# Order of DMA issues in the projection behind the attention: gamma, beta and router weights behind two tiles of parked rows

## The chip, the cores and the metric

The kernel runs on one core of a Trainium2 chip. The core has five engines that work side by side, each with its own instruction stream: TensorE (PE, matrix products), VectorE (DVE), ScalarE (ACT), GpSimd (POOL) and SyncE (SP, which here issues nearly all transfers). They are ordered among each other by semaphores only. Transfers between the device memory (DRAM) and the on-chip memory are carried out by 16 DMA engines. The metric is the time of one execution of the whole program in microseconds (us) on the device, the median of several executions.

## The reference

The program is two layers of a graph transformer over 1250 nodes with 768 features. Layer 0 has a graph attention, a linear attention and a feed-forward part with 3 experts; layer 1 has a graph convolution, another linear attention, and then a transformer block with a mixture of 8 experts. Only this last block matters here:

```python
x = x + _attention(_layer_norm(x, ln1_g, ln1_b), qkv_w, qkv_b, proj_w, proj_b)
xn = _layer_norm(x, ln2_g, ln2_b).reshape(B * N, C)
moe_out = _moe_mlp(xn, gate_w, w1, b1, w2, b2).reshape(B, N, C)
return x + moe_out
```

`_attention` ends with `o @ proj_w + proj_b`. `_layer_norm` subtracts the mean of a row, multiplies by the inverse root of its variance, then multiplies by `ln2_g` (gamma) and adds `ln2_b` (beta). `_moe_mlp` begins with `logits = xn @ gate_w`, the router, whose weights are `gate_w` (768 x 8).

## The kernel before

The program is a row of stages, one after the other; between two stages all engines meet, since each stage is a block of its own whose end they all reach before the next begins. The stage that is changed is `att_proj`, a call of the function `stage_rows`: the projection behind the attention, the layer norm behind it, and the router's logits. Ahead of it stands `stage_attention`, behind it `stage_moe`, the expert stage.

The 1250 rows are worked on in 10 tiles (NT) of 125 rows (TT). The attention needed on-chip memory, so it wrote two tensors to DRAM at its start, "parked" them: `z_rows` (in the buffer `y_mem`), to which the projection is added, and `x_rows`, the running total, to which the result is added. `att_proj` brings both back, tile by tile, each with a semaphore of its own (`unparked[n][t]`).

Each transfer of rows is cut into two issues by `SPRAY`, of 112 and of 13 rows. A row of 768 float32 is 3072 bytes, so that a tile of one tensor has 336.0 + 39.0 = 375 KB.

SyncE issues, in this order (L351 to L366): six pieces of the projection's weights, the bias spread to all 125 rows, the parked rows of tiles 0 to 9 (per tile two issues for z and two for x, L357), the router weights (L359, one issue), and gamma and beta, spread to 125 rows each (L366, four issues, all on the semaphore `gb_loaded`). The lines L360 to L362 and L367 to L370 belong to other calls of the function. Then, per tile, it waits for the normalised rows, stores them to DRAM (L375), waits for the total and stores that (L379).

TensorE, step by step s = 0 to 11: `sum_up(s)`, the projection of tile s (L402, 24 matmuls); `turn_back(s-1)`, which turns the normalised rows of tile s-1 by six transposes (L413); `gates(s-2)`, the router's logits of tile s-2 (L422, 12 matmuls in the trace). It waits for `w_loaded` at the first tile, for the projection sums to be taken out of the bank two tiles earlier, and before `turn_back(t)` for the flat rows of tile t (`shifted`, set by L538). `gates(0)` waits for `gate_loaded`.

VectorE, step s: first `normalize(s-1)`, then `before(s)`, `add(s)`, the total, and `measure(s)`. In lines: L524 inverse of the deviation; L531 normalised rows into `flat[t % 3]`; L536 times gamma; L538 plus beta; L484 bias onto the z rows (waits for `unparked[0][s]`); L502 projection onto them, twice (waits for `sum_up(s)`); L562 total (waits for `unparked[1][s]`); L517 and L519 statistics. The waits for gamma and beta and for a store stand in `normalize`:

```python
if i == norms - 1 and t >= 3:
    dve.wait_ge(turned, t - 2)
    if y_dram is not None:
        dve.wait_ge(y_stored[t % 3], 32 * (t // 3))
...
if gamma_rows is not None:
    if t == 0:
        dve.wait_ge(gb_loaded, 64)
```

ScalarE takes the root of the variance (L442), copies the transposes out of the banks (L456), and copies the logits (L463). GpSimd has no work in this stage.

Of the kernel before, what the change touches and what calls it, by code (L numbers as in the profile page):

```python
# [19 lines left out]
NT = N // TT  # L20
# [45 lines left out]
SPRAY = ((0, 112), (112, TT))  # L66
# [210 lines left out]
def stage_rows(nc, g, name, rows, linear=None, turn=None, sigmoid=False, times=None, total=None, z_rows=None,  # L277
# [8 lines left out]
    with ExitStack() as c:  # L286
# [31 lines left out]
        unparked = [[g.sem(f"{name}_unparked{n}_{t}") for t in range(NT)] for n in range(len(parked))]  # L318
# [22 lines left out]
        with nc.Block() as block:  # L341
            @block.sync
            def _(sp):
                if linear is not None:
                    w_of, b_of = linear["w"], linear["bias"]
                    if linear.get("expert") is not None:
                        e = sp.value_load(linear["expert"], min_val=0, max_val=w_of.shape[0] - 1)
                        w_of, b_of = w_of[bass.ds(e, 1)].squeeze(0), b_of[bass.ds(e, 1)].squeeze(0)
                    w_v = w_of.rearrange("(k f) m -> f k m", f=P)
                    for k in range(kt):  # L350
                        sp.dma_start(w_sb[:, k], w_v[:, k]).then_inc(w_loaded[k], 16)  # L351
                    for p0, p1 in SPRAY:
                        sp.dma_start(bias_wide[p0:p1, :], b_of.rearrange("(o m) -> o m", o=1).partition_broadcast(p1 - p0)).then_inc(bias_loaded, 16)
                for t in range(NT):
                    for n, (to, rows_of) in enumerate(parked):
                        for p0, p1 in SPRAY:
                            sp.dma_start(to[p0:p1, t], rows_of[p0:p1, t]).then_inc(unparked[n][t], 16)  # L357
                if gate is not None:
                    sp.dma_start(wg[:, :, :], gate[0].rearrange("(k f) e -> f k e", f=P)).then_inc(gate_loaded, 16)  # L359
                if gamma is not None:  # L360
                    sp.dma_start(gb[:, 0], gamma.rearrange("(k p) -> p k", p=P), allow_slow_non_contiguous=True).then_inc(gb_loaded, 16)
                    sp.dma_start(gb[:, 1], beta.rearrange("(k p) -> p k", p=P), allow_slow_non_contiguous=True).then_inc(gb_loaded, 16)  # L362
                if gamma_rows is not None:
                    for i, part in enumerate((gamma_rows, beta_rows)):
                        for p0, p1 in SPRAY:
                            sp.dma_start(gb_rows[p0:p1, i], part.rearrange("(o m) -> o m", o=1).partition_broadcast(p1 - p0)).then_inc(gb_loaded, 16)  # L366
                if refill is not None:  # L367
                    for p0, p1 in SPRAY:
                        sp.dma_start(refill[0][p0:p1], refill[1][p0:p1]).then_inc(refilled, 16)
                    sp.wait_ge(refilled, 32)  # L370
                if y_dram is not None:
                    for t in range(NT):
                        sp.wait_ge(flat_ready, t + 1)
                        for p0, p1 in SPRAY:
                            sp.dma_start(y_dram[t * TT + p0:t * TT + p1, :], flat[p0:p1, t % 3]).then_inc(y_stored[t % 3], 16)  # L375
                        if total_out is not None:
                            sp.wait_ge(totalled, t + 1)
                            for p0, p1 in SPRAY:
                                sp.dma_start(total_out[t * TT + p0:t * TT + p1, :], total[p0:p1, t]).then_inc(total_stored, 16)  # L379
                    sp.wait_ge(gate_kept, NT)  # L380
                    sp.dma_start(gate[1], logit[:, :]).then_inc(gate_stored, 16)
                    for i in range(3):
                        sp.wait_ge(y_stored[i], 32 * ((NT - i + 2) // 3))
                    sp.wait_ge(gate_stored, 16)
                    if total_out is not None:
                        sp.wait_ge(total_stored, 32 * NT)
# [2136 lines left out]
```

## Time and profile before

| | us |
|---|---|
| median of 3 runs | 3240.58 (3238.79 to 3241.0) |
| the profiled execution | 3241.3 |
| its span, first to last instruction | 3239.2 |
| TensorE busy in the span | 2814.4 (87%) |
| VectorE busy | 1732.5 (53%) |
| ScalarE busy | 782.3 (24%) |

Busy time is the time in which an engine works on an instruction; a matrix product's end is modelled. In the trace, a line such as L402 is line 402 of the kernel below; `out<-in` gives the names of buffers, `x24` a count. What stands in square brackets behind an instruction is the idle time of its engine ahead of it and who ended it. `PEclk` is the TensorE clock that was granted, as a share of 2.4 GHz. The DMA share is the mean busy share of the 16 DMA engines; it can be a little over 1.

### The profile page before, as it was taken

What the parts mean: (1) busy time and instruction counts of PE and PEld (TensorE: products, weight loads), DVE (VectorE), ACT (ScalarE), POOL (GpSimd) and SP (SyncE); (2) the same over time, 40 slices, a digit from 0 to 9 for tenths busy, and PEclk for the clock granted to TensorE, in tenths of its full rate; (3) what the DMA queues carried; (4) which work ended last, traced back from release to release, by engine and by line L of the source; (5) the groups of instructions that cost most, each with busy time, mean ns of one, the idle gap of its engine ahead of it and who ended that gap; (6) DMA issues with size and microseconds to landing.
All of it is one profiled execution on the core that took longest, in us unless ns stands there. A gap on an engine that the chain in (4) does not pass through costs nothing. (4 is left out here: it accounts for less than half of the span.)

```text
span 3239.2 us, 33562 instructions
## 1 busy us (share of the span) xinstructions
PE 2814.4 (87%) x10948; PEld 1851.3 (57%) x10949; DVE 1732.5 (53%) x3011; ACT 782.3 (24%) x1372; POOL 94.7 (3%) x104
## 2 busy tenths in 40 slices
PE   6887699978888866899999969799999999775998
PEld 4555476654344343555677755467667667443665
DVE  7887477852999962800065556345345345154222
ACT  0112211100556531110011115232332332200211
POOL 0000000000000000000000000200000000000232
PEclk9999699989999977999999979799999999887999
DMA  2001222232122101000100010300000000336632
GB/s 52 0 0 36 73 56 58 68 92 53 51 59 55 47 8 34 34 1 0 33 21 27 16 35 1 114 15 23 19 5 23 19 5 9 106 108 233 170 81 47
DMA packets 96041, 152.98 MB, mean 47 GB/s; under 512 B 18891, under 2 KB 70323, under 8 KB 95317
## 3 DMA queue, kind: packets, MB, share of 16 engines
q1 hardware_dynamic: 89897, 133.40, 14.1%
q0 software_dynamic: 6048, 18.31, 2.6%
q8 instruction: 59, 0.97, 0.1%
q14 instruction: 37, 0.30, 0.0%
HBM read 121.80 MB, written 32.63 MB: 48 GB/s over the span
## 5 line engine op out<-in xcount | busy, mean ns | idle before, releaser
L912 PE MATMUL bank<-gat_ring,ft_one 125*128 125x418 f32 x720 | 279.4, 530 | 64.4 <-DVE gat_ring L862 64.4
L1873 PE MATMUL bank<-att_prob,att_v 125*128 125x418 f32 x720 | 306.1, 515 | 6.7 <-ACT att_raw L1924 6.7
L1974 DVE TENSOR_REDUCE att_top<-bank 125x1 f32<-125x418 f32 x360 | 201.2, 588 | 134.8 <-PE bank L1844 133.0
L912 PEld LDWEIGHTS bank<-gat_ring,ft_one 125*128 125x128 f32 x720 | 130.6, 191 | 211.2 <-DVE gat_ring L862 106.3
L1916 ACT ACTIVATE att_prob<-bank 125x418 f32<-125x418 f32 x360 | 160.7, 522 | 367.6 <-PE bank L1862 367.3
L260 PE MATMUL bank<-y_mem,hot_dst 125*125 x1125 | 215.7, 345 | 35.9 <-DVE y_mem L208 32.0
L260 PEld LDWEIGHTS bank<-y_mem,hot_dst 125*125 x1125 | 153.9, 137 | 96.8 <-issue 56.5
L208 DVE TENSOR_SCALAR y_mem<-node_ids,edge_cols 125x1250 f16 x375 | 203.2, 542 | 0.0
L1097 DVE CUSTOM_DVE_ANT_0 counts_T<-a_wide,no_edge 125x1250 bf16<-125x1250 f32 x120 | 174.9, 1458 | 31.8 <-DVE pair_max L1097 14.6
L825 ACT ACTIVATE gat_ring<-gat_ring,a_cols 125x1250 f32<-125x1250 f32 x120 | 159.3, 1335 | 126.5 <-DVE gat_ring L857 125.7
L857 DVE SCALAR_TENSOR_TENSOR gat_ring<-v_wide,a_shift,u_wide 125x1250 f32<-125x1250 f32 x120 | 180.1, 1502 | 9.5 <-DMA v_wide<-uv_rows_dram 9.5
L402 PE MATMUL bank<-mix_proj_w,o_T 128*125 128x384 f32 x480 | 161.3, 498 | 21.8 <-DMA mix_proj_w<-in_L_mix_w_proj_dram 17.7
L862 DVE SCALAR_TENSOR_TENSOR gat_ring<-gat_ring,counts_T 125x1250 f32<-125x1250 f32 x120 | 173.5, 1446 | 0.2 <-ACT gat_ring L825 0.2
L1844 PE MATMUL bank<-att_k_a,att_q_a 128*125 128x418 f32 x360 | 165.7, 505 | 8.0 <-DVE att_k_b L1958 3.5
L1861 PE MATMUL bank<-att_q_a,att_k_a 128*125 128x418 f32 x360 | 163.9, 455 | 5.6 <-DVE att_q_b L1982 5.6
L1830 PE MATMUL bank<-zn_T,att_w 128*128 128x416 f32 (+1 forms) x432 | 159.0, 519 | 6.7 <-DMA att_w<-in_L_ffn_qkv_w_dram 6.7
L1573 PE MATMUL bank<-mix_w,y_mem 128*125 128x256 f32 x720 | 159.7, 381 | 0.0
L1873 PEld LDWEIGHTS bank<-att_prob,att_v 125*128 125x128 f32 x720 | 134.1, 190 | 42.5 <-issue 31.5
L1041 PE MATMUL bank<-counts_T,y_mem 128*125 128x256 f32 x720 | 156.4, 379 | 0.0
L1041 PEld LDWEIGHTS bank<-counts_T,y_mem 128*125 128x125 f32 x720 | 135.2, 188 | 21.8 <-issue 1.9
L1573 PEld LDWEIGHTS bank<-mix_w,y_mem 128*125 128x125 f32 x720 | 134.6, 189 | 21.3 <-issue 1.9
L402 PEld LDWEIGHTS bank<-mix_proj_w,o_T 128*125 128x125 f32 x480 | 91.9, 193 | 88.2 <-DMA mix_proj_w<-in_L_mix_w_proj_dram 18.4
(390 smaller groups left out, 3959.9 us busy)
## 6 DMA issues: line engine op xcount, KB each, us to landing
moe_w<-in_L_ffn_w_dram SPq DMA_DIRECT2D x16, 1152.0 KB, 14.3
counts_T<-in_L_mix_w_qkv_dram SPq DMA_DIRECT2D x18, 384.0 KB, 4.3
mix_w<-in_L_mix_W_qkv_dram SPq DMA_DIRECT2D x18, 384.0 KB, 3.4
att_w<-in_L_ffn_qkv_w_dram SPq DMA_DIRECT2D x18, 384.0 KB, 4.1
a_wide<-a_rows_dram SPq DMA_DIRECT2D x12, 546.9 KB
u_wide<-uv_rows_dram SPq DMA_DIRECT2D x12, 546.9 KB
v_wide<-uv_rows_dram SPq DMA_DIRECT2D x12, 546.9 KB
counts_dram<-counts_T SPq DMA_DIRECT2D x1, 5468.8 KB
```

The lines of the kernel that those rows point to most:

```text
L208: op = dve.tensor_scalar(hot_src[:, bass.ds(slot, 1), e].squeeze(1), node_ids16[:, :], edge_cols[:, 0, e, bass.ds(t, 1)], None, ALU.is_equal)
L260: op = pe.matmul(ps[n][0:TT, 0:w], hot_dst[:, bass.ds(slot, 1), e].squeeze(1), hot_src[:, bass.ds(slot, 1), e, c0:c0 + w].squeeze(1), star ...
L402: op = pe.matmul(ps[2 * (t % 2) + h][0:TT, 0:HALF], linear["src"][:, k, cols], w_sb[:, k, part], start=(k == 0), stop=(k == kt - 1))
L857: dve.scalar_tensor_tensor(out=ring[:, i % SLOTS], in0=v_wide[:, h], scalar=g.a1_shift[:, j, bass.ds(2 * p + h, 1)], in1=u_wide[:, h], op0 ...
L862: dve.scalar_tensor_tensor(out=ring[:, i % SLOTS], in0=ring[:, i % SLOTS], scalar=1.0, in1=g.counts_T[:, i % NT], op0=ALU.min, op1=ALU.mul ...
L912: op = pe.matmul(ps[3 * h + n][:, 0:w], ft_one[:, h, j], ring[:, i % SLOTS, c0:c0 + w], start=(j == 0), stop=(j == NT - 1))
L1041: op = pe.matmul(ps[3 + t // 2][0:TT, (t % 2) * 256:(t % 2) * 256 + 256], src[:, kk, t * TT:(t + 1) * TT], w[:, kk, 1:3, :], start=(kk == ...
L1097: dve.tensor_tensor_reduce(masked[:, :], a1_wide[:, h], g.no_edge[:, b], 1.0, -BIG, ALU.subtract, ALU.max, pair_max[:, b, h:h + 1]).then_i ...
L1573: op = pe.matmul(ps[KV_BANKS[b]][0:TT, (t % 2) * 256:(t % 2) * 256 + 256], src[:, kk, t * TT:(t + 1) * TT], w[:, kk, 1:3, :], start=(kk == ...
L1844: op = pe.matmul(bank[0:TT, 0:wd], q_a[r % 2][:, a, t * TT:(t + 1) * TT], k_a[r % 2][:, a, c0:c0 + wd], start=True, stop=True)
L1873: op = pe.matmul(ps[n][:, 0:wd], v[r % 2][:, j, h:h + 2], prob[:, i % 2, c0:c0 + wd], start=(j == 0), stop=(j == NT - 1))
L1974: dve.tensor_reduce(top[:, t, n:n + 1], bank[0:TT, 0:wd], AX_X, ALU.max).then_inc(side_free, 1)
```

## The change

Four lines of SyncE's program become a helper, `unpark(t0, t1)`, that issues the parked rows of tiles t0 to t1 - 1. It is called for tiles 0 and 1 where the loop stood, and for tiles 2 to 9 behind gamma and beta. The issues, their sizes and their semaphores stay the same. The other calls of `stage_rows` have no parked rows, and `unpark` issues nothing in them.

```diff
             def _(sp):
+                def unpark(t0, t1):
+                    for t in range(t0, t1):
+                        for n, (to, rows_of) in enumerate(parked):
+                            for p0, p1 in SPRAY:
+                                sp.dma_start(to[p0:p1, t], rows_of[p0:p1, t]).then_inc(unparked[n][t], 16)
+
...
-                for t in range(NT):
-                    for n, (to, rows_of) in enumerate(parked):
-                        for p0, p1 in SPRAY:
-                            sp.dma_start(to[p0:p1, t], rows_of[p0:p1, t]).then_inc(unparked[n][t], 16)
+                unpark(0, 2)
                 if gate is not None:
                     sp.dma_start(wg[:, :, :], gate[0].rearrange("(k f) e -> f k e", f=P)).then_inc(gate_loaded, 16)
...
                             sp.dma_start(gb_rows[p0:p1, i], part.rearrange("(o m) -> o m", o=1).partition_broadcast(p1 - p0)).then_inc(gb_loaded, 16)
+                unpark(2, NT)
                 if refill is not None:
```

## Rows read from the trace of the kernel before

**Rows 1.** Chain of waits in 2790 to 2970, its earliest link: start us, us, what

```profile
2946.25 0.06 issue
```

**Rows 2.** Waits in 2800 to 2960: who waited for whom, us, times, longest

```profile
PE bank L413 <- DVE att_proj_flat L538: 26.9, 2, 22.4
DVE att_proj_flat L536 <- DMA att_proj_gb_rows<-in_L_ffn_ln_b_dram: 23.6, 1, 23.6
DVE y_mem L502 <- PE bank L402: 22.7, 9, 3.4
```

**Rows 3.** Timeline of TensorE: start us, us, engine, line, operation

```profile
2809.59 18.77 PE L402 MATMUL bank<-att_proj_w,o_T 128*125 128x384 f32 x48 [14.15 <-DMA att_proj_w<-in_L_ffn_proj_w_dram]
2850.74 1.51 PE L413 MATMUL bank<-ident,att_proj_flat 125*128 125x125 f32 x6 [22.38 <-DVE att_proj_flat L538]
2852.04 10.21 PE L402 MATMUL bank<-att_proj_w,o_T 128*125 128x384 f32 x24
2862.09 0.80 PE L413 MATMUL bank<-ident,att_proj_flat 125*128 125x125 f32 x6
...
2872.05 0.80 PE L413 MATMUL bank<-ident,att_proj_flat 125*128 125x125 f32 x6
2872.78 1.45 PE L422 MATMUL bank<-att_proj_y_tile,att_proj_wg 128*8 128x125 f32 x12
2874.17 8.01 PE L402 MATMUL bank<-att_proj_w,o_T 128*125 128x384 f32 x24
2882.01 0.81 PE L413 MATMUL bank<-ident,att_proj_flat 125*128 125x125 f32 x6
...
2938.48 1.44 PE L413 MATMUL bank<-ident,att_proj_flat 125*128 125x125 f32 x6 [4.48 <-DVE att_proj_flat L538]
```

**Rows 4.** Timeline of VectorE, tiles 0, 1 and 3

```profile
2819.15 0.96 DVE L484 TENSOR_TENSOR y_mem<-y_mem,att_proj_bias_wide 125x768 f32<-125x768 f32 x1 [12.99 <-DMA y_mem<-parked_z_dram]
...
2824.41 0.68 DVE L531 TENSOR_SCALAR att_proj_flat<-y_mem,att_proj_mv,att_proj_rstd 125x768 f32<-125x768 f32 x1
2848.73 0.96 DVE L536 TENSOR_TENSOR att_proj_flat<-att_proj_flat,att_proj_gb_rows 125x768 f32<-125x768 f32 x1 [23.64 <-DMA att_proj_gb_rows<-in_L_ffn_ln_b_dram]
...
2857.11 0.96 DVE L538 TENSOR_TENSOR att_proj_flat<-att_proj_flat,att_proj_gb_rows 125x768 f32<-125x768 f32 x1
...
2876.00 0.68 DVE L531 TENSOR_SCALAR att_proj_flat<-y_mem,att_proj_mv,att_proj_rstd 125x768 f32<-125x768 f32 x1
```

**Rows 5.** Timeline of SyncE's queue; the duration is that of issuing

```profile
2809.21 1.67 SPq L353 DMA_DIRECT2D att_proj_bias_wide<-in_L_ffn_proj_b_dram  x2
2810.93 1.59 SPq L357 DMA_DIRECT2D y_mem<-parked_z_dram  x2
...
2832.19 8.26 SPq L366 DMA_DIRECT2D att_proj_gb_rows<-in_L_ffn_ln_g_dram  x2
2840.49 1.28 SPq L366 DMA_DIRECT2D att_proj_gb_rows<-in_L_ffn_ln_b_dram  x2
```

**Rows 6.** Stretches: us, busy per engine (count), PEclk, DMA share, GB/s

```profile
2820.00:2842.00 22.00, 8.36 (x26) 4.50 (x25) 4.07 (x9) 0.29 (x1) 0.00 (x0) 0.79 1.04 279
2842.00:2848.00 6.00, 0.00 (x0) 0.00 (x0) 0.00 (x0) 0.00 (x0) 0.00 (x0) 0.50 0.73 199
2828.40:2832.00 3.60, 0.00 (x0) 0.00 (x0) 0.00 (x0) 0.00 (x0) 0.00 (x0) 1.00 1.05 282
2850.00:2857.00 7.00, 6.26 (x15) 3.98 (x16) 6.39 (x11) 1.04 (x3) 0.00 (x0) 0.52 0.35 110
```

**Rows 7.** Issues: size; gamma's, ns min/median/max; landing: router weights, then projection weights

```profile
y_mem<-parked_z_dram SPq DMA_DIRECT2D x10, 336.0 KB
...
L366 SPq DMA_DIRECT2D att_proj_gb_rows<-in_L_ffn_ln_g_dram x2: 1098/4106/7114, 2832.2 to 2839.3; - x2
...
DMA to landing us min/median/max: 15.2/15.2/15.2
...
DMA to landing us min/median/max: 3.1/5.9/7.8
```

## The prediction

> **What bounds the kernel now.** I read the page's header and its chain of waits first. The chain is no help inside this stage: its earliest link stands at the boundary to the expert stage, at 2946.25 us [rows 1]. The boundary itself is what matters. The expert stage starts only when every engine has left the projection stage, so whatever that stage (2806.4 to 2946.2 us) gives up is given to the whole span, unless an engine other than the one freed holds the stage open.
>
> Next the waits inside the stage, longest first [rows 2]. TensorE's transposes (L413) sit 22.4 us in one wait behind VectorE's flat rows, and VectorE's multiplication by gamma (L536) sits 23.6 us in one wait behind the DMA of the gamma/beta rows; the other long ones, 14.15 and 12.99 us, are for the first weights and rows at the stage's start [rows 3, 4], and stay. The second causes the first. The time-ordered list of TensorE shows it [rows 3]: two tiles of projection end at 2828.37, nothing runs until 2850.74, then a tile takes about 10 us. The one of VectorE shows the same hole from inside tile 0 [rows 4]: L531 of tile 0 ends at 2825.09, L536 begins at 2848.73. TensorE's program order is projection 0, projection 1, transposes 0, projection 2, so projection 2 can't slip past the transposes.
>
> Why the DMA is late stands in SyncE's list [rows 5]: between the bias and gamma there are 40 issues of parked rows (two per tile and tensor). The DMA engines are full throughout: share 1.04 at 279 GB/s between 2820 and 2842 [rows 6]. So the hole is transfer time of rows that are needed only later, in front of 768 KB of constants that are needed first.
>
> **The change part by part.** Nothing is removed or added; issue order alone changes. The issues before it (six weights, two bias, eight for tiles 0 and 1) keep their places, so TensorE's first two tiles, L484 at 2819.15 and L531 of tile 0 stay where they are. Router weights, gamma and beta move in front of the rows of eight tiles.
>
> Step 1, when gamma and beta land. Moved behind them are 8 tiles x 2 tensors x 375 KB (336.0 for 112 rows [rows 7], so 39 for 13) = 16 x 384,000 B = 6.14 MB. At 279 GB/s [rows 6] that is 22.0 us. VectorE was released at 2848.73 [rows 4], so it would be at 2826.7. From the other side: the first z rows were there at 2819.15 [rows 4]; behind them now come x of tile 0, both of tile 1, gamma and beta (5 x 384,000 B) and 24 KB of router weights = 1.94 MB, or 7.0 us, thus 2826.1. I take 2826.5. Bound above: the router weights' 24 KB go in very small pieces; in 2842 to 2848, where they and the end of the queue lie, 1.19 MB (6 us at 199 GB/s [rows 6]) took 1.7 us longer than at 279 GB/s. If all of this is theirs, the forward sum becomes 2827.8. Bound below: anything before 2826.3 gains nothing, as TensorE is busy.
>
> The backward sum takes all 16 DMA engines as loaded alike. The Trainium skill (DMA: Bandwidth & Descriptors, "Why a DMA increments its semaphore by 16 and not by 1") says that a transfer is spread over the largest number of engines up to 16 that divides its rows, the lowest-numbered ones: here 112 rows over 16 and 13 rows over 13, so most engines carry 8 rows of a part and three carry 7. By it the 16 parts would be worth 22.0 x 8 / 7.81 = 22.5 us, and the landing 2826.2. The trace agrees with uneven engines as far as the throughput goes that falls before the last landing, from 279 to 199 GB/s [rows 6]. By either figure TensorE waits at most half a microsecond (step 2).
>
> Step 2, when TensorE goes on. From L536's start to the transposes it took 2850.74 - 2848.73 = 2.01 us [rows 3, 4]. So the transposes of tile 0 start at 2828.5, against TensorE's own end of projection 1 at 2828.37: idle about 0.1 us. This removes 2850.74 - 2828.5 = 22.2 us. Bounds: 22.5 (never before TensorE is free, 2828.2 with the overlap that rows show between groups) and 20.9 (landing 2827.8).
>
> Step 3, TensorE's clock. After the hole the granted clock is down at the 1.2 GHz level (0.52 of 2.4 GHz over 2850 to 2857) [rows 6]. It had been 1.00 up to 2832, 3.6 us into the hole. Transposes 0 plus projection 2 took from 2850.74 to 2862.09 = 11.35 us [rows 3]. At the full clock the same two groups take 0.73 us (2872.05 to 2872.78) and 7.84 us (2874.17 to 2882.01) = 8.57 us [rows 3]. With no hole the clock stays at the 2.4 GHz level: another 2.8 us. Even 1.4 us of idleness (the late bound) would leave it up, by the 3.6 us that these rows show.
>
> Step 4, what VectorE and the rows of later tiles do. After tile 0, VectorE needs the same 7.4 us (2848.73 + 1.95 to 2858.06) to bring flat rows of tile 1 [rows 4]: 2828.4 + 7.4 = 2835.8, before projection 2 ends at 2828.5 + 8.57 = 2837.1. It then waits for TensorE as it does in every later tile (2.7 us of slack per tile [rows 2, 4]). The parked rows: z of tile 2 lands one part (1.4 us) after beta, 2827.9, wanted at about 2835.8; each later tile comes every 2.75 us and is wanted every 10 us (2872.05 to 2882.01 [rows 3]). The last lands near 2848.7, where beta landed, wanted at 2835.8 + 70 = 2906. Router weights land before gamma; first wanted at 2837.8. These edits are hidden by 8 us and more.
>
> Step 5, the stores. SyncE issues everything in one order, so the store of flat rows of tile 0 (L375) now stands behind the 32 moved issues, and its data behind their 6.14 MB: it lands about one part after the queue is drained, 2848.7 + 1.4 = 2850.1. Behind it waits VectorE's L531 of tile 3, which reuses this buffer: 2876.00 before [rows 4], 2851.0 after a shift of 25. That is on time by 0.9 us, and 2.7 us of VectorE's slack lie behind it. Cost 0; price if it lands after 2853.7: a microsecond for each, once. The next (tile 1's, wanted at 2861) has 7 us more. This is what is late next, and it is the only wait which the change makes tighter.
>
> Step 6, the stage's end. Tiles 2 to 9 run at TensorE's pace as before, so transposes 1, at 2862.09 before, and everything after go to 2837.1: the shift is 22.2 + 2.8 = 25.0 us. In the tail TensorE's clock had fallen (transposes of tile 9 in 1.44 us where 0.81 is usual) after 4.5 us idle [rows 3]. Where exactly it falls can differ after the shift: +-1.5 us (1.44 - 0.81 = 0.6, and as estimate 0.9 more for the router matmuls behind them). I take 0.
>
> **Sum.** The profiled execution took 3241.3 us (span 3239.2 and 2.1 around it). 3241.3 - 25.0 = 3216.3. It was 0.7 above the median, 3240.58, so the median after should be 3215.6, 0.8% less.
>
> **The rivals.**
>
> A: SyncE is held at gamma. Its two gamma issues took 8.26 us and beta's 1.28 [rows 5], and the first of them 7.11 us alone [rows 7]. If that belongs to the broadcast or to what stands ahead of it, rather than to a full queue, gamma begins at 2815.9 (right after router weights), beta is issued at 2825.4, and with the 3.1 us that the quickest weight load needed from issue to landing [rows 7] it lands at 2828.5. Transposes start at 2830.5; gain 20.2 + 2.8 = 23.0, or 20.2 if the clock falls: 3217.6 to 3220.4. Against: the bias, a broadcast of the same form, took 1.67 us for both issues on an empty queue, and beta's took 1.28 just behind gamma [rows 5].
>
> B: the store decides. If the store of tile 0 needs after the queue as long as the router weights did (15.2 us from issue [rows 7], issued about 2841), it lands at 2856, 2.5 us behind VectorE's slack: gain 22.5, time 3218.1. The same page (section "Anatomy of one DMA") states that completion to device memory can be surprisingly slow; no row here shows a store's landing under load.
>
> C: no change. If the queue doesn't work in the order of issue, but shares its engines among all that is issued, gamma and beta still land when all 11 MB do, at 2848.7: 3240.6. Against: the first z rows were there at 2819.15, 29.6 us before the last landing, with tiles being issued behind them all the time [rows 4, 5]. The page's "Queues, rings and completion order" likewise has each engine take descriptors in the order of its ring.
>
> D: slower, through SyncE. The moved issues now run against a queue that is full, with router, gamma and beta pieces in it. If each of the 32 takes 4.1 us, as gamma's two did on average [rows 7], SyncE is free at 2820 + 131 = 2951, the store of tile 0 lands at 2953 or later, and L531 of tile 3 moves from 2876.00 to 2953: 77 us later, 3318. It becomes a loss from the point at which the store lands after 2876, that is from 1.6 us per issue. Against: the 40 issues of before and the router's took 2832.19 - 2810.93 = 21.3 us in all, 0.5 each, while the engines were just as full [rows 5, 6].
>
> **Numbers.** Forecast 0.83, A 0.08, B 0.04, C 0.03, D 0.02. The forecast's own range is 3213.5 to 3218.5: first step 22.5 to 20.9, tail +-1.5, and the spread of 2.2 us between the runs shown. I stretch it to 3212.5 to 3219.5, which takes in B and most of A. A difference of 0.2%, 6.5 us, is what can be told from none: forecast, A and B are faster by more (0.95), C is the same (0.03), D slower (0.02).
>
> **What would show it.** Step 1: the wait of L536 for gamma/beta shrinks from 23.6 to 1 or 2 us, L536 of tile 0 near 2826.5. Step 2: TensorE's wait at L413 in tile 0 goes from 22.4 to under 1 us. Step 3: granted clock 1.00 through 2828 to 2840, and the group of 24 projection matmuls behind transposes 0 takes 8.0 instead of 10.2 us. Step 4: no new wait of L484, L562 or L422 for a DMA. Step 5: if wrong, L524 or L531 of tile 3 begins later than 2851.0, behind a store. Step 6: the boundary at 2921.2 instead of 2946.2, the expert stage's length unchanged. The prediction is wrong if gamma and beta land after 2830, if the store of tile 0 lands after 2855, or if the expert stage gets longer.

## The result and the profile after

The changed kernel takes 3217.44 us (median of 4 runs, 3213.03 to 3220.55), the kernel before 3239.68 beside it (4 runs, 3235.51 to 3241.0). The ratio is 0.9929, with a 95% interval of 0.9917 to 0.9941: 23 us less (19 to 27); the two medians themselves differ by 22.2. Forecast were 25.0 us less and 3215.6 us. The direction held, and the median lies in the range. The gain was some 2 to 3 us smaller than forecast: three terms inside the sum were off, all in the same direction. The absolute time came within 1.8 us of the forecast partly by luck, since the kernel before also measured 0.9 us less than the 3240.58 on which the forecast stands. The profiled execution, 3220.55 us, was the slowest of the four and lies outside the range.

The line numbers have moved by the helper: L402 of before is L406, L413 is L417, L422 is L426, L531 is L535, L536 is L540, L538 is L542, and the parked rows' issue L357 is L348, and the router weights' L359 is L362.

The waits of the profile after, in 2800 to 2935 (who waited for whom, us in total, times, longest):

```profile
DVE y_mem L506 <- PE bank L406: 20.6, 8, 2.7
...
PE bank L417 <- DVE att_proj_flat L542: 7.7, 2, 4.5
...
DVE att_proj_flat L540 <- DMA att_proj_gb_rows<-in_L_ffn_ln_b_dram: 3.2, 1, 3.2
```

They answer to [rows 2]: VectorE's wait for gamma and beta has gone from 23.6 to 3.2 us, and TensorE's two waits at the transposes (tiles 0 and 9) add up to 7.7 us, where the first alone was 22.4. The 4.5 us that are now the longest of the two are those of tile 9, as before.

TensorE in order of time, after (start us, us, line, count, idle before it):

```profile
2809.74 17.13 PE L406 MATMUL bank<-att_proj_w,o_T 128*125 128x384 f32 x48 [13.99 <-DMA att_proj_w<-in_L_ffn_proj_w_dram]
2830.11 1.51 PE L417 MATMUL bank<-ident,att_proj_flat 125*128 125x125 f32 x6 [3.25 <-DVE att_proj_flat L542]
2831.41 8.72 PE L406 MATMUL bank<-att_proj_w,o_T 128*125 128x384 f32 x24
2839.97 0.81 PE L417 MATMUL bank<-ident,att_proj_flat 125*128 125x125 f32 x6
...
2916.37 1.51 PE L417 MATMUL bank<-ident,att_proj_flat 125*128 125x125 f32 x6 [4.48 <-DVE att_proj_flat L542]
2917.81 4.66 PE L426 MATMUL bank<-att_proj_y_tile,att_proj_wg 128*8 128x125 f32 x24
```

VectorE, after:

```profile
2819.37 0.96 DVE L488 TENSOR_TENSOR y_mem<-y_mem,att_proj_bias_wide 125x768 f32<-125x768 f32 x1 [13.12 <-DMA y_mem<-parked_z_dram]
...
2824.18 0.68 DVE L535 TENSOR_SCALAR att_proj_flat<-y_mem,att_proj_mv,att_proj_rstd 125x768 f32<-125x768 f32 x1
2828.10 0.96 DVE L540 TENSOR_TENSOR att_proj_flat<-att_proj_flat,att_proj_gb_rows 125x768 f32<-125x768 f32 x1 [3.25 <-DMA att_proj_gb_rows<-in_L_ffn_ln_b_dram]
...
2853.88 0.68 DVE L535 TENSOR_SCALAR att_proj_flat<-y_mem,att_proj_mv,att_proj_rstd 125x768 f32<-125x768 f32 x1
```

SyncE's issues, after:

```profile
2806.52 2.74 SPq L357 DMA_DIRECT2D att_proj_w<-in_L_ffn_proj_w_dram  x6
...
2815.11 2.17 SPq L369 DMA_DIRECT2D att_proj_gb_rows<-in_L_ffn_ln_g_dram  x2
2817.32 1.28 SPq L369 DMA_DIRECT2D att_proj_gb_rows<-in_L_ffn_ln_b_dram  x2
2818.64 0.82 SPq L348 DMA_DIRECT2D y_mem<-parked_z_dram  x2
...
2835.69 1.12 SPq L348 DMA_DIRECT2D x_rows<-parked_x_dram  x2
2836.86 1.29 SPq L379 DMA_DIRECT2D moe_y_dram<-att_proj_flat  x2
```

Stretches of the profile after (us, busy and count of PE, PEld, DVE, ACT, POOL, granted clock, DMA share, GB/s):

```profile
2819.00:2828.00 9.00, 7.87 (x25) 4.28 (x23) 4.92 (x9) 0.29 (x1) 0.00 (x0) 1.00 1.06 239
2828.50:2846.50 18.00, 16.39 (x62) 10.42 (x63) 14.93 (x25) 2.22 (x7) 0.00 (x0) 0.91 1.04 253
2826.90:2829.00 2.10, 0.00 (x0) 0.00 (x0) 0.90 (x1) 0.00 (x0) 0.00 (x0) 1.00 1.05 259
2829.00:2833.00 4.00, 2.89 (x9) 2.28 (x10) 3.83 (x7) 0.00 (x0) 0.00 (x0) 0.58 1.04 251
```

What is to be seen: VectorE gets gamma and beta at 2828.10, before it was 2848.73 [rows 4]. TensorE's hole is 3.25 us, not 22.38 [rows 3]. The DMA engines are as full as before (share 1.04), but bring 239 to 253 GB/s, not 279 [rows 6]. The granted clock falls in the small hole too: it was 1.00 until 2829.6, after 2.7 us without work, and back at 1.00 from 2833.

The earlier stages of this program differ by some microseconds from one execution to the next: in the profiles below the stage begins anywhere between 2800.6 and 2806.9. So I measure the stage: from the first weight issue on SyncE's queue (2806.43 before, 2806.52 after) to the boundary at which the chain of waits begins (2946.25 [rows 1]; 2925.09 after, 0.18 us ahead of ScalarE's table load in both, by which I take it elsewhere). It is 139.8 us before and 118.6 after. What follows the boundary took 292.95 and 293.4 us (up to 293.6 in the other runs). The 21.3 us of difference split as follows:

| part | before | after | gained | forecast |
|---|---|---|---|---|
| start of the stage to transposes of tile 0 | 44.31 | 23.59 | 20.7 | 22.2 |
| transposes of tile 0 to those of tile 1 | 11.35 | 9.86 | 1.5 | 2.8 |
| tiles 1 to 9 | 76.39 | 76.40 | 0.0 | 0.0 |
| transposes of tile 9 to the boundary | 7.77 | 8.72 | -0.95 | 0 |

### The profile page after: what moved, and what is told of

Same layout as the page of the kernel before. It is cut to its first block and busy times, and to the rows that moved or that the text cites. A ratio compares the mean times of both kernels' runs of the same rounds, so it can differ in the third digit from the quotient of the medians.

```text
span 3218.5 us, 33562 instructions
## 1 busy us (share of the span) xinstructions
PE 2814.7 (87%) x10948; PEld 1849.2 (57%) x10949; DVE 1732.6 (54%) x3011; ACT 782.6 (24%) x1372; POOL 94.7 (3%) x104
## 5 line engine op out<-in xcount | busy, mean ns | idle before, releaser
L406 PE MATMUL bank<-mix_proj_w,o_T 128*125 128x384 f32 x480 | 161.7, 499 | 22.0 <-DMA mix_proj_w<-in_L_mix_w_proj_dram 17.8
L406 PEld LDWEIGHTS bank<-mix_proj_w,o_T 128*125 128x125 f32 x480 | 92.0, 193 | 89.2 <-DMA mix_proj_w<-in_L_mix_w_proj_dram 18.5
```

Source lines behind the costliest of these rows:

```text
L406: op = pe.matmul(ps[2 * (t % 2) + h][0:TT, 0:HALF], linear["src"][:, k, cols], w_sb[:, k, part], start=(k == 0), stop=(k == kt - 1))
```

## The experiments

All stages below are measured as above, each in one profiled execution; times are medians (of 4 runs, 10 for six_tiles and before_filled_short) with the ratio to the kernel before, which was run beside each group of kernels (medians 3239.68 to 3241.76), and its 95% interval. "Landing" is the end of VectorE's wait for gamma and beta, counted from the stage's start.

| kernel | time, us | ratio | stage | landing | transposes 0 start | to transposes 1 |
|---|---|---|---|---|---|---|
| before | 3239.68 | | 139.8 | 42.3 | 44.3 | 11.35 |
| after | 3217.44 | 0.9929 (0.9917 to 0.9941) | 118.6 | 21.6 | 23.6 | 9.86 |
| after_again | 3216.45 | 0.9930 (0.9914 to 0.9947) | 116.0 | 21.4 | 23.4 | 8.44 |
| six_tiles | 3231.09 | 0.9971 (0.9961 to 0.9980) | 129.6 | 32.1 | 34.1 | 11.36 |
| one_tile | 3214.41 | 0.9924 (0.9907 to 0.9940) | 115.6 | no wait | 22.6 | 8.44 |
| no_tile | 3218.10 | 0.9930 (0.9914 to 0.9947) | 118.4 | no wait | 24.7 | 8.44 |
| router_later | 3216.12 | 0.9927 (0.9910 to 0.9943) | 115.3 | 20.7 | 22.7 | 8.44 |
| two_flats | 3223.34 | 0.9946 (0.9930 to 0.9963) | 125.4 | 21.6 | 23.6 | 8.44 |
| best_short | 3212.41 | 0.9910 (0.9894 to 0.9927) | 111.9 | no wait | 20.9 | 8.44 |

**The same kernel again.** No edit.

> The changed kernel once more. Its first profile gave a stage of 118.6 us (first weight issue to the boundary of the expert stage) against 139.8 before, with gamma and beta landing 1.6 us later than forecast at a throughput of 252 instead of 279 GB/s. Theory 1 (the router's small pieces, now early in the queue, put the 16 DMA engines out of step and lower the throughput for the rest of the queue): again 245 to 260 GB/s over the moved rows, landing 8.7 us behind the first z rows, stage 118 to 119 us. Theory 2 (throughput differs between executions, whatever the order): anywhere from 250 to 280 GB/s, landing 7 to 9 us behind the z rows, stage 115 to 119 us. Against the kernel before: 21 to 24 us less.

TensorE in this execution:

```profile
2805.74 18.78 PE L406 MATMUL bank<-att_proj_w,o_T 128*125 128x384 f32 x48 [14.02 <-DMA att_proj_w<-in_L_ffn_proj_w_dram]
2825.95 0.86 PE L417 MATMUL bank<-ident,att_proj_flat 125*128 125x125 f32 x6 [1.43 <-DVE att_proj_flat L542]
2826.65 7.91 PE L406 MATMUL bank<-att_proj_w,o_T 128*125 128x384 f32 x24
2834.39 0.81 PE L417 MATMUL bank<-ident,att_proj_flat 125*128 125x125 f32 x6
...
2910.79 1.47 PE L417 MATMUL bank<-ident,att_proj_flat 125*128 125x125 f32 x6 [4.49 <-DVE att_proj_flat L542]
```

Stretches of it:

```profile
2816.00:2824.00 8.00, 8.00 (x26) 4.67 (x25) 4.87 (x10) 0.30 (x1) 0.00 (x0) 1.00 1.06 254
2824.50:2842.50 18.00, 16.57 (x68) 10.29 (x68) 15.72 (x25) 2.21 (x7) 0.00 (x0) 1.00 1.04 277
```

Theory 2 holds for the moved rows. The order of issue is the same, and they now come at 277 GB/s, not 253: their throughput is not set by the order. The order of before shows it too: 279 GB/s in its profile, 255 in a later one (before_filled_short, 2827.5 to 2841). What is left of theory 1 is told under router_later. The hole is 1.43 us, because TensorE needs 18.78 us for its first two tiles and not 17.13; the clock stays up, and the transposes of tile 1 follow 8.44 us after those of tile 0, where the first profile took 9.86. So one program has two stage lengths, 118.6 and 116.0 us, and the clock, which fell in the hole of 3.25 us and not in that of 1.43, makes 1.4 of the difference, the tail 1.0 (7.76 against 8.72), the landing 0.2.

**More rows ahead, and fewer.** The edit is the bound of the two calls: 6, 1 or 0 in place of 2.

```diff
-                unpark(0, 2)
+                unpark(0, 6)
...
-                unpark(2, NT)
+                unpark(6, NT)
```

> Six tiles of parked rows instead of two stand ahead of the router weights, gamma and beta. Theory (landing = bytes ahead by throughput, one for one in time): 4 tiles x 768,000 B = 3.07 MB more ahead, 11.0 us at 279 GB/s or 12.2 at 252: VectorE's wait for gamma and beta grows from 3.25 to 14.3 to 15.5 us, TensorE's idle time by the same, projection 2 runs at the low clock throughout (10.2 instead of 8.7 us), stage 131 to 132.5 us, time 7 to 9 us under the kernel before. Rival (SyncE is held at gamma, not the queue's bytes): the wait grows by less than half of that, since gamma's issue alone sets it, and the stage stays under 126 us.

SyncE's gamma and beta in six_tiles, and VectorE's wait for them:

```profile
2817.25 6.33 SPq L369 DMA_DIRECT2D att_proj_gb_rows<-in_L_ffn_ln_g_dram  x2
2823.62 1.19 SPq L369 DMA_DIRECT2D att_proj_gb_rows<-in_L_ffn_ln_b_dram  x2
2833.38 0.96 DVE L540 TENSOR_TENSOR att_proj_flat<-att_proj_flat,att_proj_gb_rows 125x768 f32<-125x768 f32 x1 [13.37 <-DMA att_proj_gb_rows<-in_L_ffn_ln_b_dram]
```

The landing goes from 21.4 to 32.1, by 10.6 us; 3.07 MB at 279 GB/s are 11.0. Counted from the first z rows, which came early here, it goes by 11.7 to 12.4 us. VectorE's wait, 13.4 us, is 0.9 under what I wrote and the stage, 129.6, 1.4 under: in this execution the first rows, too, came after 11.7 and not 12.7 to 13.4 us. The rival (SyncE held at gamma) fails: gamma's issue does take 6.33 us here, but it has ended 9.8 us before the landing. What counts are the bytes ahead. The time, 10.0 us under the kernel before, is above the 7 to 9 expected; the profiled execution was the fastest of its ten.

> Only tile 0's parked rows stand ahead of the router weights, gamma and beta. Theory (bytes ahead): 768,000 B less, 2.75 to 3.05 us earlier, so VectorE waits 0.2 to 0.5 us for gamma and beta and TensorE at most 0.3; then the clock stays up and projection 2 takes 8.0 us: stage 118.6 - 2.9 - 1.2 = 114.5 us (114 to 115.5), 25 us under the kernel before. Rows of tile 1 land 2.9 us after beta, near 2828, wanted when flat rows of tile 0 are done, 2827: VectorE may wait 1 us there, within its slack. Rival (landing is bound by the issue and the router's pieces, not by tile 1's rows): the wait stays at 2 us or more and the stage at 117 us or more.

VectorE in one_tile:

```profile
2814.22 0.96 DVE L488 TENSOR_TENSOR y_mem<-y_mem,att_proj_bias_wide 125x768 f32<-125x768 f32 x1 [13.88 <-DMA y_mem<-parked_z_dram]
2817.73 0.96 DVE L566 TENSOR_TENSOR x_rows<-x_rows,y_mem 125x768 f32<-125x768 f32 x1 [1.42 <-DMA x_rows<-parked_x_dram]
...
2821.20 0.96 DVE L540 TENSOR_TENSOR att_proj_flat<-att_proj_flat,att_proj_gb_rows 125x768 f32<-125x768 f32 x1
...
2846.41 0.68 DVE L535 TENSOR_SCALAR att_proj_flat<-y_mem,att_proj_mv,att_proj_rstd 125x768 f32<-125x768 f32 x1 [0.89 <-DMA moe_y_dram<-att_proj_flat]
```

L540 waits for no DMA any more; TensorE idles 0.63 us, more than the 0.3 I had given; the transposes come 22.6 us after the start. The stage is 115.6, at the edge of what I wrote (its tail took 8.2 us). The first rows are now what decides: z of tile 0 lands 13.6 us after the start, x of tile 0 makes VectorE wait once more. That the transposes start 0.8 to 1.0 us earlier than with two tiles ahead is what is shown; by stage and time (3214.41, interval 0.9907 to 0.9940) the two can't be told apart.

> Router weights, gamma and beta stand ahead of all parked rows. Theory (each transfer lands at its bytes ahead by throughput): 792 KB more ahead of z of tile 0, 2.8 to 3.3 us: L484's line waits until about 16 us after the stage's start instead of 13; then bias, sums, total, statistics, normalisation take 5.9 us and gamma and beta 1.95 without a wait: transposes 0 start about 25 us after the start, against 22.6 with one tile ahead and 23.4 to 23.6 with two. Stage 117.5 to 120 us, if the clock falls at the upper end: 1.5 to 4 us worse than with one tile ahead. Rival (only gamma's and beta's landing counts, the earlier the better): stage 115 us or less.

It is as the theory has it: L484's counterpart starts 17.1 us after the start (forecast about 16), the transposes at 24.7, the stage is 118.4, of which 8.8 are a long tail. "The earlier the better" is wrong: against one tile ahead, the constants ahead of the first rows cost 2.1 us at the transposes, and one tile too many ahead of the constants 0.8 to 1.0. Transposes 0 start at 24.7, 22.6, 23.4 to 23.6, 34.1 and 44.3 us with 0, 1, 2, 6 and 10 tiles ahead.

**Router weights behind the rows of tiles 2 and 3.**

```diff
                 unpark(0, 2)
-                if gate is not None:
-                    sp.dma_start(wg[:, :, :], ...).then_inc(gate_loaded, 16)
...
-                unpark(2, NT)
+                unpark(2, 4)
+                if gate is not None:
+                    sp.dma_start(wg[:, :, :], ...).then_inc(gate_loaded, 16)
+                unpark(4, NT)
```

> As the changed kernel, but the router weights go behind the rows of tiles 2 and 3, so gamma and beta stand directly behind the two first tiles. Theory 1 (router pieces cost queue time and put the engines out of step): gamma and beta land 1.5 to 2 us earlier (7.0 us behind the first z rows instead of 8.7), throughput until then 275 GB/s or more, TensorE idles under 2 us, stage 115 to 116.5 us. Theory 2 (throughput differs between executions whatever the order; 24 KB cost nothing): landing and stage as in the repeated run of the changed kernel within 0.5 us. Router weights land near 2836, wanted near 2838: no wait at L422-type matmuls either way.

SyncE and VectorE in this run:

```profile
2811.43 0.85 SPq L367 DMA_DIRECT2D att_proj_gb_rows<-in_L_ffn_ln_g_dram  x2
...
2816.44 0.96 DVE L489 TENSOR_TENSOR y_mem<-y_mem,att_proj_bias_wide 125x768 f32<-125x768 f32 x1 [12.91 <-DMA y_mem<-parked_z_dram]
2824.48 0.96 DVE L541 TENSOR_TENSOR att_proj_flat<-att_proj_flat,att_proj_gb_rows 125x768 f32<-125x768 f32 x1 [2.16 <-DMA att_proj_gb_rows<-in_L_ffn_ln_b_dram]
```

Gamma and beta land 8.04 us behind the first z rows. With the router's pieces ahead it was 8.73, 8.05 and 8.95 us (after, after_again, two_flats). One run without them, three with them that span 0.9 us: from the landings a cost between 0 and 0.9 us for the 24 KB is all that can be said, and what I expected (7.0 us) did not come. The stage, 115.3, is no verdict either, as the stages of one kernel span 2.6 us.

The stretches say more. The router weights landed 18.3 us after the stage's start in after_again and 27.5 us in router_later. Before, in and after the 4 us at 14 to 18 us in the first, and at 22 to 26 us in the second:

```profile
2812.50:2816.50 4.00, 4.00 (x14) 2.37 (x13) 0.61 (x1) 0.00 (x0) 0.00 (x0) 1.00 1.05 277
2816.50:2820.50 4.00, 4.00 (x14) 2.27 (x13) 3.47 (x7) 0.30 (x1) 0.00 (x0) 1.00 1.08 237
2820.50:2824.50 4.00, 4.00 (x13) 2.06 (x11) 1.40 (x3) 0.00 (x0) 0.00 (x0) 1.00 1.05 273
...
2821.80:2825.80 4.00, 3.79 (x12) 1.88 (x10) 1.80 (x3) 0.00 (x0) 0.00 (x0) 1.00 1.05 264
2825.80:2829.80 4.00, 3.31 (x15) 2.23 (x16) 3.86 (x6) 0.00 (x0) 0.00 (x0) 1.00 1.08 229
2829.80:2833.80 4.00, 4.00 (x14) 2.39 (x13) 3.50 (x8) 1.04 (x3) 0.00 (x0) 1.00 1.06 242
```

The dip moves with the pieces: it stands just ahead of their landing in six_tiles as well (241 between 272 and 271 GB/s, landing at 29.1 us), in two_flats (221, then 271, landing at 18.4) and in after (224 between 266 and 249, landing at 18.6). So the pieces do slow the queue where they lie. As an estimate from these rows, 4 us at 237 instead of 275 GB/s leave out 0.15 MB, or 0.55 us; the five executions give 0.4 to 0.7 (two_flats against the 271 behind). In no_tile no dip stands out. That the pieces slow the rest of the queue is not shown: behind them it goes on at 277 in after_again, and at 242 in router_later.

SyncE's side shows as well: gamma's two issues take 0.79 to 0.85 us where no router pieces stand ahead of them (router_later with two tiles; best, best_warm and their short forms with one); with the pieces ahead they take 2.00, 1.38, 2.17 to 2.69, 6.33 and 7.03 to 8.26 us for 0, 1, 2, 6 and 10 tiles.

**What is next: the store.** Two buffers for the normalised rows (`nb = 2` for this stage, 3 elsewhere, in place of 3 in `flat[t % 3]`, the semaphores and the waits).

> The changed kernel with two instead of three buffers for the normalised rows in this stage, so that tile 2 (not tile 3) waits for the store of tile 0. In two runs with less delay, VectorE waited 0.9 and 1.1 us at tile 3 until 45.8 and 46.1 us after the stage's start for this store. Theory (the store lands behind the moved rows, at 45 to 47 us after the start, and is paid in full beyond VectorE's slack): tile 2's L531, due near 36 us, waits 9 to 11 us; TensorE's transposes of tile 2 come 6 to 7.5 us late; stage 116 to 118.6 + 6.5 = 122.5 to 125 us, 15 to 18 us under the kernel before. Rival (the store overtakes the queued rows, the waits at tile 3 had another cause): no wait over 2 us, stage 116 to 119 us.

VectorE and TensorE in two_flats:

```profile
2847.03 0.68 DVE L536 TENSOR_SCALAR att_proj_flat<-y_mem,att_proj_mv,att_proj_rstd 125x768 f32<-125x768 f32 x1 [8.93 <-DMA moe_y_dram<-att_proj_flat]
...
2849.74 1.51 PE L418 MATMUL bank<-ident,att_proj_flat 125*128 125x125 f32 x6 [5.44 <-DVE att_proj_flat L543]
2851.19 2.67 PE L427 MATMUL bank<-att_proj_y_tile,att_proj_wg 128*8 128x125 f32 x12
```

The theory holds, with a term missing: tile 2 waits 8.93 us for the store of tile 0, until 44.9 us after the start; TensorE idles 5.44 us and comes back at the low clock (0.52 over 2849.7 to 2856). From the transposes of tile 1 to those of tile 9 it is 84.9 us and not 76.4: 8.5 us, where I had expected 6.5 without the clock. The stage is 125.4 against 116.0 and 118.6 with three buffers; the medians differ by 6 to 7 us. The store does stand behind all parked rows, and beyond the slack it is paid in full.

**The price of the clock by itself.** The kernel before, with products that nobody reads in TensorE's hole:

```diff
+                fillers = {0: 65} if parked else {}
                 for s in range(NT + LAG + 1):
...
+                    if s - LAG in fillers:
+                        for n in range(fillers[s - LAG]):
+                            pe.matmul(ps[7][0:TT, 0:HALF], linear["src"][:, n % kt, 0:TT], w_sb[:, n % kt, 0:HALF], start=True, stop=True)
```

> The kernel before, with 65 more matmuls (128x384, results never read) on TensorE ahead of the transposes of tile 0, to fill its 22.4 us hole; the order of transfers stays. They take 65 x 0.326 = 21.2 us and leave about 1.2 us idle. Theory (2.8 us of the forecast were TensorE's low clock after the hole, by itself): transposes 0 plus projection 2 take 8.6 instead of 11.35 us, stage 139.8 - 2.8 = 137.0 us, the hole's own 22 us stay. Rival (the low clock came with the full DMA queue or cost nothing on the path): stage 139 to 140 us.

I had mis-sized the filling: each float32 product shows as two entries of 0.324 us, so it took 42.1 us. The stage was 156.2 us and the time 3257.45 (ratio 1.0055, 1.0038 to 1.0071). The run answers its question all the same. TensorE worked through the whole hole and met the transposes without a pause:

```profile
2867.95 0.81 PE L413 MATMUL bank<-ident,att_proj_flat 125*128 125x125 f32 x6
2868.59 7.91 PE L402 MATMUL bank<-att_proj_w,o_T 128*125 128x384 f32 x24
2876.33 0.81 PE L413 MATMUL bank<-ident,att_proj_flat 125*128 125x125 f32 x6
```

That is 8.38 us from transposes 0 to transposes 1 at a granted clock of 1.00, where the same order of transfers without the filling took 11.35 [rows 3]. With 33 products instead of 65:

> The kernel before with 33 added products of 128x384 on TensorE ahead of the transposes of tile 0, results never read. In the first try each product showed as two matmul entries of 0.324 us, so that 65 of them took 42 us and overran the 22.4 us hole; 33 take 21.4 us and end about 1 us before the transposes' rows are ready. Theory (low clock after the hole costs 2.8 us by itself): transposes 0 plus projection 2 take 8.6 instead of 11.35 us, stage 139.8 - 2.8 = 137.0 us, time within 0.2% of the kernel before but some 3 us less. Rival (the low clock costs nothing on the path): stage 139 to 140 us.

TensorE in before_filled_short:

```profile
2826.96 21.45 PE L432 MATMUL bank<-att_proj_w,o_T 128*125 128x384 f32 x66
2853.82 1.51 PE L413 MATMUL bank<-ident,att_proj_flat 125*128 125x125 f32 x6 [5.42 <-DVE att_proj_flat L542]
2855.13 8.98 PE L402 MATMUL bank<-att_proj_w,o_T 128*125 128x384 f32 x24
```

Neither theory nor rival: gamma and beta landed 2.6 us later in this execution (44.9), so TensorE idled 5.42 us all the same and came back at the low clock (0.50 until 2856, 1.00 from 2858), and transposes 0 to transposes 1 took 10.12 us. The stage was 142.3 us, the time 3239.0 (0.9993, 0.9984 to 1.0003). The price of the clock shows elsewhere too: where TensorE comes back at the full clock, transposes 0 to transposes 1 take 8.44 us in six executions of the table, in whatever order the transfers stand; after 12.1 us of idleness (six_tiles) it is 11.36, as before. That is 2.9 us; forecast 2.8. It isn't the full queue that brings the clock down: in after_again the queue was full (DMA share 1.04) and the clock at 1.00.

**A kernel that beats both.** One tile ahead, the router weights behind tiles 1 to 3, and added products in the 4.5 us in which TensorE waits for the last tile's rows.

> Only tile 0's rows ahead of gamma and beta, router weights behind tiles 1 to 3, and 12 matmuls (3.9 us) on TensorE in its 4.5 us wait ahead of the transposes of the last tile, results never read. Theory: as with one tile ahead, 115.6 us, less up to 0.4 us of idle time and less 1.2 to 1.7 us in the tail, which took 7.76 to 8.7 us with the low clock (transposes 1.43 to 1.51 instead of 0.81 us, router matmuls behind them likewise): stage 113.8 to 114.5 us, 25 to 27 us under the kernel before. Rival (the tail is bound by ScalarE and the store, not by the clock): stage 115 to 116 us.

> As best, and 12 more matmuls (128x128 on the identity) at the stage's start, while TensorE waits for the first weights: about 2.8 us. Theory: the clock rises some 3 us earlier, so the first two tiles of projection take 17.2 instead of 18.8 us (in one profile of the changed kernel the clock rose early and they took 17.1); but the flat rows of tile 0 are ready only about 22.5 us after the start, so TensorE gains 0 to 0.3 us on the path and idles 1.5 to 2 us: stage as best within 0.5 us. Rival (TensorE's first tiles are the path): stage 1.5 us under best.

These two also put one product of the expert stage into another bank than the one from which VectorE reads it, so that the slots of the experts, and with them the output, are not those of the program; only their projection stage is used here (what follows it took 293.0 and 293.4 us, as otherwise). The filling was twice too long here too (8.0 us) and put off the transposes of tile 9 by 3.3 us: the stages were 115.9 and 115.2 us, the times 3217.39 (0.9925, 0.9909 to 0.9942) and 3215.16 (0.9925, 0.9908 to 0.9941). 115.9 lies where the rival had it, but its reason is refuted: the tail behind the last transposes took 6.1 us and not 7.8 to 8.7. With half the filling and the product in its own bank:

> One tile of rows ahead of gamma and beta, router weights behind tiles 1 to 3, and 6 added products (12 entries, 3.9 us) in TensorE's 4.5 us wait ahead of the transposes of the last tile, results never read. With 12 products (8.0 us) the transposes came 3.3 us late, but the tail behind them took 6.1 us instead of 7.8 to 8.7. Theory: stage 115.9 - 3.3 = 112.6 us (112.3 to 113.3), 27 us under the kernel before. Rival (the added products push the transposes back again): stage 114 us or more.

> As best_short, and 12 products on the identity at the stage's start. With the long filling this start took TensorE's first two tiles from 18.7 to 15.9 us and the transposes of tile 0 from 21.74 to 21.04 us after the start. Theory: the same 0.7 us, since VectorE's rows of tile 0 are ready only then: stage 111.9 us (111.5 to 112.6), 28 us under the kernel before. Rival (what is won there is lost to the store of tile 0, for which VectorE waited 2.4 us at tile 3, near its slack of 2.7): stage as best_short.

The end of best_short on TensorE:

```profile
2906.78 4.13 PE L437 MATMUL bank<-att_proj_w,o_T 128*125 128x384 f32 x12
2911.33 0.86 PE L418 MATMUL bank<-ident,att_proj_flat 125*128 125x125 f32 x6 [0.41 <-DVE att_proj_flat L547]
2912.12 2.74 PE L427 MATMUL bank<-att_proj_y_tile,att_proj_wg 128*8 128x125 f32 x24
```

The router's last 24 entries take 2.74 us at the full clock, against 4.66 after and 3.77 before. The stage is 111.9 us, the time 3212.41 (four runs, 3208.12 to 3213.43; the eight runs of the changed kernel span 3213.03 to 3220.55). The warm start adds nothing that can be told: stage 112.1, time 3211.95 (0.9911, 0.9894 to 0.9927); in best_short the clock happened to rise early by itself, and its first two tiles took 17.2 us. So best_short is some 28 us below the kernel before, and 4 to 5 below the changed one by the medians (4 to 7 by the stages).

## Why the prediction was right, and where it was off

**Step 1, the landing.** The mechanism was right: 2, 6 and 10 tiles ahead move it as bytes by throughput (21.4 to 21.6, 32.1 and 42.3 us after the start). The Trainium skill (DMA: Bandwidth & Descriptors, "Queues, rings and completion order") has each engine take descriptors in the order of its ring; these landings agree. The size was off: forecast 2826.5, measured 2828.10, 8.73 us behind the first z rows (8.05 in the second profile) and not 7.0. I carried the 279 GB/s over as if it were fixed; it was 239 in the stretch up to the landing, and 254 in the second profile. Part of that is the router's pieces, which I had put into the late bound only: by the estimate above they are worth 0.4 to 0.7 us of the 1.7 that I allowed. And the sum of bytes by throughput, even at the throughput measured, falls short: 1.94 MB are 8.1 and 7.7 us, measured 8.73 and 8.05; why, stays open. The backward sum was too large as well: the 16 parts were worth 20.7 to 20.9 us from the stage's start, not 22.0, and still less the 22.5 of unevenly loaded engines. For those I had the fall to 199 GB/s before the last landing as a sign, but the router's pieces lie there too, and no run shows single engines.

**Step 2, TensorE's start.** Landing + 2.01 us was exact (2828.10 to 2830.11). "Idle about 0.1 us" was wrong, 3.25 us. Of it, 1.6 us are the late landing. For the rest, 1.5 us, the failing step is the premise that TensorE ends projection 1 at 2828.37: the clock rose three microseconds earlier in this execution (0.72 already in 2812 to 2813, before it was 0.64 in 2815 to 2816), and it was free at 2826.87. That the first two tiles take 17.1 or 18.8 us, with no change to them, was not in my range; it widens the hole without putting off the transposes, but in the wider hole the clock fell (step 3).

**Step 3, the clock.** The price per event was right (2.9 us). That "even 1.4 us of idleness would leave it up" was right as well (1.43 us, clock 1.00). But I had no case for a hole of 3 us: the clock was 1.00 to 2829 and 0.58 in 2829 to 2833, so that half of the price, 1.4 us, was paid in this execution and none in the next.

**Step 4** was right: no DMA wait at L488, L566 or L426 after tile 0, tiles 1 to 9 take what they took.

**Step 5, the store,** was right to a microsecond or two: named as the one wait that gets tight. Forecast landing 43.7 us after the start, found at 44.9 to 46.1 (two_flats, best_short, one_tile, router_later); in the last three tile 3 waits 0.9 to 1.8 us, inside VectorE's slack of 2.7, and TensorE's pace does not change. After has none, because its tile 3 came only at 47.4.

**Step 6, the tail:** +-1.5 was given, 0.95 was lost in this execution and nothing in the next.

**The sum.** 3241.3 - 25.0 = 3216.3 against a profiled 3220.55: short by 1.5 + 1.3 + 0.95 in the stage and 0.5 behind it. The second profile, 23.8 us less in the stage, is 1.2 us short of the forecast; by the medians the two runs of the changed kernel are 22.2 and 24.7 us under the kernel before.

**The rivals.** A has nearly the time of the first profile (3217.6 to 3220.4 forecast) for a wrong reason: gamma and beta were issued by 2818.60, 9.5 us before they landed. B's store costs nothing with three buffers. C, that the order doesn't matter, is refuted by the landings with 2, 6 and 10 tiles ahead. D is refuted by SyncE's list: the 32 moved issues took 2836.81 - 2818.64 = 18.2 us, 0.57 each. (By D's own numbers the loss would begin at 1.7 us per issue, not 1.6.)

## What to carry to other kernels

The transfers of this queue landed in about the order of issue, at the summed bytes by the throughput, so sort them by when each is first wanted: in best_short one tile of rows, then gamma and beta, three more tiles, the router weights, the rest; both too late and too early cost. Take a throughput from one execution as good for the next only to within 10%, and less where a transfer in small pieces lies in between. Before forecasting that a hole closes to zero, price the few microseconds that remain on both sides: when the waiting engine is really free, and whether its clock falls in what is left. After moving loads forward, look for stores behind them: with one buffer fewer, the same order cost 8.5 us between two tiles of the stage.

## What the runs showed that I had not expected

The same rows, from the same queue with the same DMA share of 1.04 to 1.05, came at 253 or 277 GB/s in two executions of the changed kernel, and at 279 or 255 in the order of before; within an execution they came slowest, down to 221 GB/s over 4 us (two_flats), where the router weights' 24 KB lay among them. The granted clock fell after 2.7 us of idleness in one execution (2826.9 to about 2829.6) and was still up after 3.6 us in another [rows 6]; with idle times of 0.6 to 2.7 us (one_tile to no_tile) the transposes took 0.86 us, so it had stayed. The issue of one and the same broadcast took SyncE from 0.79 to 8.26 us, depending on what stood in the queue ahead of it, and with two tiles ahead the router weights' small pieces, 24 KB, made 2.2 to 2.7 us of 0.85.
